# Layer 1's pooled mean taken from the pieces of x and the instance norm's numbers, and taps made during a load in two halves

**Trace summary.** How to read it: one execution, slowest core, us unless ns; L and a number is a source line. 1 busy time by engine, 2 the same in 40 slices (tenths; PEclk the granted TensorE clock), 3 DMA queues, 4 the chain that set the end, 5 groups by cost and what they waited for, 6 DMA issues and landing times. The chain is left out here.

```text
span 8731.1 us, 83167 instructions
## 1 busy us (share of the span) xinstructions
PE 6947.3 (80%) x29716; PEld 4229.0 (48%) x29716; DVE 6740.0 (77%) x10055; ACT 4539.4 (52%) x7040; POOL 1063.7 (12%) x1262
## 2 busy tenths in 40 slices
PE   5777778887779788797787877888877988878779
PEld 3333325653357424663256532565335742466258
DVE  6999779877897868978699777987789786893041
ACT  2455565456545565455753656545654557533421
POOL 1111111111111111111111011111111111110000
PEclk7888889888889889898898988888888988988889
DMA  2222222222221212222122222212222121221110
GB/s 75 75 68 81 62 56 65 54 69 58 55 71 51 72 50 59 71 58 68 49 55 69 66 65 56 65 54 69 58 55 71 51 74 47 63 68 40 33 31 17
DMA packets 195309, 517.67 MB, mean 59 GB/s; under 512 B 16142, under 2 KB 75196, under 8 KB 189212
## 3 DMA queue, kind: packets, MB, share of 16 engines
q1 hardware_dynamic: 194876, 512.11, 21.3%
HBM read 434.20 MB, written 77.86 MB: 59 GB/s over the span
## 5 line engine op out<-in xcount | busy, mean ns | idle before, releaser
L737 DVE TENSOR_TENSOR_SCAN scan_work<-decay,state,scan_work 128x384 f32<-128x384 f32 x2304 | 2210.6, 1000 | 2.4
L775 PE MATMUL psum<-scan_work,ident 128*128 128x384 f32 x3378 | 1536.5, 569 | 534.5 <-DVE scan_work L722 320.9
L767 POOL COPY state<-scan_work 128x2 f32<-128x2 f32 x1152 | 1035.2, 899 | 6609.7 <-DVE scan_work L737 6609.7
L712 DVE TENSOR_TENSOR scan_work<-delta_u,b_and_c 128x768 f32<-128x768 f32 x1152 | 1090.9, 947 | 486.0 <-PE psum L775 311.2
L673 ACT ACTIVATE decay<-delta,A 128x384 f32<-128x384 f32 x2304 | 1206.1, 602 | 344.3 <-DVE scan_work L737 213.3
L775 PEld LDWEIGHTS psum<-scan_work,ident 128*128 128x128 f32 x3378 | 666.6, 215 | 1173.6 <-DVE scan_work L722 410.5
L717 DVE TENSOR_TENSOR scan_work<-scan_work,b_and_c 128x768 f32<-128x768 f32 x1152 | 1100.2, 955 | 38.7 <-POOL state L767 2.0
L1677 PE MATMUL psum<-arena 96*96 96x144 f32 x6016 | 793.1, 291 | 136.3 <-PEq L231 136.3
L1677 PEld LDWEIGHTS psum<-arena 96*96 96x96 f32 x6016 | 774.4, 167 | 204.6 <-issue 182.0
L1445 ACT ACTIVATE arena<-psum,fc1b 128x1104 f32<-128x1104 f32 (+1 forms) x400 | 472.6, 1181 | 349.9 <-PE psum L1412 348.8
L1412 PE MATMUL psum<-arena,fc_tiles 32*128 32x368 f32 (+1 forms) x2400 | 437.5, 618 | 266.8 <-ACT arena L1445 227.6
(11 more groups left out here) (171 smaller groups left out, 9301.1 us busy)
## 6 DMA issues: line engine op xcount, KB each, us to landing
b_and_c<-bc_scratch SPq DMA_DIRECT2D x384, 768.0 KB, 5.1
arena<-w_hat_scratch SPq DMA_DIRECT2D x8, 2304.0 KB, 13.4
arena<-w_minus_scratch SPq DMA_DIRECT2D x40, 432.0 KB, 4.1
fused_scratch<-gates SPq DMA_DIRECT2D x48, 288.0 KB, 2.9
arena<-fused_scratch SPq DMA_DIRECT2D x8, 1728.0 KB, 10.0
arena<-in_x SPq DMA_DIRECT2D x8, 1728.0 KB, 14.1
spec_in_scratch<-arena SPq DMA_DIRECT2D x48, 288.0 KB, 3.8
arena<-spec_out_scratch SPq DMA_DIRECT2D x16, 864.0 KB, 10.0
```

The source lines that it names most:

```text
L712: nc.vector.tensor_tensor(k.hw[:, n % 3, :, :], piece.du[:, m, :].unsqueeze(1).to_broadcast([128, 2, TT]), k.bc[:, p % 2, 0, :, :], ALU.mu ...
L737: nc.vector.tensor_tensor_scan(k.hw[:, n % 3, sub, :], k.a[:, n % DEEP, sub, :], k.hw[:, n % 3, sub, :], k.state[:, at:at + 1], ALU.mult, ...
L767: nc.gpsimd.tensor_copy(k.state[:, m * NS + 2 * p:m * NS + 2 * p + 2], k.hw[:, n % 3, :, TT - 1]).then_inc(kept, 1)
L775: last = nc.tensor.matmul(piece.acc[m][:, 0:TT], k.t["ident"][:], k.hw[:, n % 3, sub, :], start=p == 0 and sub == 0, stop=p == NS // 2 - 1 ...
```

**Old kernel.**

- time, median of 3 runs: 8749.03 us (8735.13 to 8753.6)
- the profiled execution's own time, and its span: 8732.88 us, 8731.1 us
- TensorE matmul busy: 6947.3 us (80%)
- VectorE busy: 6740.0 us (77%)
- ScalarE busy: 4539.4 us (52%)
- granted TensorE clock, mean: 0.869
- VectorE busy from 7030 to 8050 us and from 8050 to 8731 us: 774.08 us, 158.13 us

**Task.**

```python
# layer 0, after the selective scan of every image
fused = einsum(out_c, fuse_w) + fuse_b
m = fused.mean(axis=(2, 3)); v = fused.var(axis=(2, 3))
x = x + (fused - m) * rsqrt(v + EPS)              # instance norm and residual
# layer 1
pooled = x.mean(axis=(2, 3))
t = relu(gamma * (pooled @ w1.T - running_mean) * rsqrt(running_var + EPS) + beta)
wt = (t @ w2.T + b2) * MASK                        # four taps per image and channel are left
x = depthwise_conv(x, wt) + bias
# layers 2 and 3: Fourier filter, channel MLPs, sedenion product (not changed)
```

**Change tried.** Layer 1's pooled mean is no longer taken by a ScalarE pass over the sum of x and the normed image. `finish` gains two ScalarE copies (in place, scaled by 1/L) per piece that sum x over the piece; `instance_norm` gains, on VectorE, the sum over the six pieces and the mean of the normed image, mean * rstd + shift. In `pooled_taps` the two ScalarE passes go, the steps of the taps come first, w2 is loaded ahead of x, x is loaded as two halves, and each of the two sums of x waits for its own half; their due times in the stage go from 0 and .1 to .6 and 1. Two semaphores are merged in `finish` and in `layer_norm`; the latter's hunks are left out here.

```diff
--- before.py
+++ after.py
@@ -473,7 +473,7 @@
 
     def __init__(self, j, x, u, delta, du, bc, acc):
         self.j, self.x, self.u, self.delta, self.du, self.bc, self.acc = j, x, u, delta, du, bc, acc
-        self.bc_out = self.delta_done = self.out_mm = None
+        self.bc_out = self.delta_done = self.out_mm = self.x_mean = None
 
 
 def fetch(k, b, piece, loaded):
@@ -782,11 +782,11 @@
 def finish(k, piece, work):
 
     nc, v = k.nc, k.t["vec384"]
-    (mean_mm, cent, sq, var_mm, root, rstd, z_mm, z_done, norm, affine, gate, out_mm, out, stored) = k.sems(14)
-    piece.out_mm, piece.out, piece.stored = out_mm, out, stored
+    (mean_mm, cent, sq, var_mm, rstd, z_mm, z_done, norm, affine, gate, out_mm, out, stored, x_mean) = k.sems(14)
+    piece.out_mm, piece.out, piece.stored, piece.x_mean = out_mm, out, stored, x_mean
     j, y, sz, fo, rs = piece.j, k.y, k.sz, k.fo, k.y_rstd
     MEAN, VAR, Z, OUT = 0, 1, 2, 2 + ND
-    emptied = [(cent, ND), (root, 1)] + [(z_done, m + 1) for m in range(ND)] + [(out, 1), (out, 2)]
+    emptied = [(cent, ND), (rstd, 1)] + [(z_done, m + 1) for m in range(ND)] + [(out, 1), (out, 2)]
 
     def bank(use):
         return work[use % len(work)]
@@ -832,7 +832,7 @@
         for m in range(ND):
             yield .58 + .02 * m
             if m == 0:
-                dve.wait_ge(rstd, 1)
+                dve.wait_ge(rstd, 2)
                 dve.wait_ge(sq, ND)
             nc.vector.tensor_tensor(y[:, m, :], y[:, m, :], rs, ALU.mult).then_inc(norm, 1)
         for m in range(ND):
@@ -848,13 +848,17 @@
             nc.scalar.activation(sz[:, m, :], y[:, m, :], ACT.Square).then_inc(sq, 1)
         yield .38
         act.wait_ge(var_mm, 1)
-        nc.scalar.activation(rs, bank(VAR)[:, 0:TT], ACT.Ln, bias=k.eps[:]).then_inc(root, 1)
-        act.wait_ge(root, 1)
+        nc.scalar.activation(rs, bank(VAR)[:, 0:TT], ACT.Ln, bias=k.eps[:]).then_inc(rstd, 1)
+        act.wait_ge(rstd, 1)
         nc.scalar.activation(rs, rs, ACT.Exp, scale=-.5).then_inc(rstd, 1)
         for m in range(ND):
             yield .45 + .05 * m
             act.wait_ge(z_mm, m + 1)
             nc.scalar.activation(sz[:, m, :], bank(Z + m)[:, 0:TT], ACT.Silu).then_inc(z_done, 1)
+        yield .6
+        for kc in range(2):
+            part = piece.x[:, kc, 0:TT]
+            nc.scalar.activation(part, part, ACT.Copy, scale=1.0 / L, accum_out=k.x_sums[:, kc, j:j + 1]).then_inc(x_mean, 1)
         for m in range(ND):
             yield .65 + .03 * m
             act.wait_ge(norm, m + 1)
@@ -916,6 +920,13 @@
         dve.wait_ge(root, 1)
         link(nc.vector.reciprocal(k.rs[:, 0:2], k.rs[:, 0:2]))
         nc.vector.scalar_tensor_tensor(shift, k.mv[:, 0, 0:4:2], -1.0, k.rs[:, 0:2], ALU.mult, ALU.mult).then_inc(rstd, 1)
+        dve.wait_ge(ended.x_mean, 2)
+        c.inc(nc.vector.tensor_reduce(k.pool[:], k.x_sums[:], AXX, ALU.add))
+        link(nc.vector.tensor_tensor(k.mv[:, 1, 0:2], k.mv[:, 0, 0:4:2], k.rs[:, 0:2], ALU.mult))
+        dve.wait_ge(rstd, 1)
+        link(nc.vector.tensor_tensor(k.mv[:, 1, 0:2], k.mv[:, 1, 0:2], shift, ALU.add))
+        c.inc(nc.vector.tensor_tensor(k.pool[:], k.pool[:], k.mv[:, 1, 0:2], ALU.add))
+        dve.wait_ge(own, c.n)
 
     def scalar(act):
         yield INSTANCE[2]
@@ -934,14 +945,15 @@
 
 
     nc, t = k.nc, k.t
-    loaded, x1, pooled, t_mm, tvec, w_mm, taps, border, own, w2_in, diagonals = k.sems(11)
+    x_first, x_second, x1, t_mm, tvec, w_mm, taps, border, own, w2_in, diagonals = k.sems(11)
     ready["border"], ready["summed_x"], ready["diagonals"] = (border, 3), (x1, 2), (diagonals, 8)
-    fused = k.fin
+    fused, x_in = k.fin, (x_first, x_second)
 
     def sync(sp):
         yield 0
-        sp.dma_start(k.xres, k.d["x"][b].rearrange("(a p) n -> p a n", p=96)).then_inc(loaded, 16)
         sp.dma_start(k.w2, k.d["w2"]).then_inc(w2_in, 16)
+        for mo in range(2):
+            sp.dma_start(k.xres[:, mo, :], k.d["x"][b].rearrange("(a p) n -> p a n", p=96)[:, mo, :]).then_inc(x_in[mo], 16)
 
     def vector(dve):
         c = Tally(own)
@@ -949,30 +961,23 @@
         def link(ins):
             dve.wait_ge(own, c.inc(ins))
 
-        for mo in range(2):
-            yield .1 * mo
-            if mo == 0:
-                dve.wait_ge(loaded, 16)
-            nc.vector.tensor_tensor(k.x1p[:, mo, 1:H + 1, 1:W + 1], fused[:, mo, :].rearrange("p (r c) -> p r c", c=W),
-                                    k.xres[:, mo, :].rearrange("p (r c) -> p r c", c=W), ALU.add).then_inc(x1, 1)
-
-        yield .6
+        yield .1
         dve.wait_ge(t_mm, 1)
         bn = t["bn"]
         link(nc.vector.tensor_scalar(k.tv[:], k.P[0:48, 0, 0:1], bn[:, 2:3], bn[:, 0:1], ALU.subtract, ALU.mult))
         link(nc.vector.tensor_scalar(k.tv[:], k.tv[:], k.bn_r[:, 0:1], bn[:, 1:2], ALU.mult, ALU.add))
         nc.vector.tensor_scalar(k.tv[:], k.tv[:], 0.0, None, ALU.max).then_inc(tvec, 1)
-        yield .75
+        yield .3
         dve.wait_ge(w_mm, 1)
         nc.vector.tensor_tensor(k.wts[:], k.P[0:96, 1, 0:8], t["b2"][:].rearrange("p a n -> p (a n)"), ALU.add).then_inc(taps, 1)
+        for mo in range(2):
+            yield .6 + .4 * mo
+            dve.wait_ge(x_in[mo], 16)
+            nc.vector.tensor_tensor(k.x1p[:, mo, 1:H + 1, 1:W + 1], fused[:, mo, :].rearrange("p (r c) -> p r c", c=W),
+                                    k.xres[:, mo, :].rearrange("p (r c) -> p r c", c=W), ALU.add).then_inc(x1, 1)
 
     def scalar(act):
-        for mo in range(2):
-            yield .2 + .2 * mo
-            act.wait_ge(x1, mo + 1)
-            nc.scalar.activation(fused[:, mo, :].rearrange("p (r c) -> p r c", c=W), k.x1p[:, mo, 1:H + 1, 1:W + 1],
-                                 ACT.Copy, scale=1.0 / L, accum_out=k.pool[:, mo:mo + 1]).then_inc(pooled, 1)
-        yield .8
+        yield .4
         act.wait_ge(taps, 1)
         for mo in range(2):
             for tap in range(4):
@@ -986,12 +991,11 @@
         nc.gpsimd.memset(k.x1p[:, :, 1:H + 1, W + 1], 0.0).then_inc(border, 1)
 
     def tensor(pe):
-        yield .55
-        pe.wait_ge(pooled, 2)
+        yield 0
         for kc in range(2):
             last = nc.tensor.matmul(k.P[0:48, 0, 0:1], t["w1"][:, kc, :], k.pool[:, kc:kc + 1], start=kc == 0, stop=kc == 1)
         last.then_inc(t_mm, 1)
-        yield .65
+        yield .15
         pe.wait_ge(tvec, 1)
         pe.wait_ge(w2_in, 16)
         for mo in range(2):
...
@@ -1876,6 +1880,7 @@
         k.mv = k.sb("mean_var", [96, 2, WH])
         k.rs = k.sb("rstd_tok", [96, WH])
         k.pool = k.sb("pooled", [96, 2])
+        k.x_sums = k.sb("x_sums", [96, 2, NT])
         k.tv = k.sb("t_vec", [48, 1])
         k.wts = k.sb("tap_weights", [96, 8])
```

More of the change, by code:

```diff
@@ L1085, in layer_norm @@
     nc, rows = k.nc, k.t["rows"]
-    root, rinv, norm, merge = k.sems(4)
+    rstd, norm, merge = k.sems(3)
     if windows is not None:
@@ L1133, in vector @@
         yield .15
-        dve.wait_ge(rinv, 1)
+        dve.wait_ge(rstd, 2)
         if windows is not None:
@@ L1150, in scalar @@
         act.wait_ge(merge, 6)
-        nc.scalar.activation(k.rs[:], k.rs[:], ACT.Ln, bias=k.eps[0:96, :], scale=1.0 / C).then_inc(root, 1)
-        act.wait_ge(root, 1)
-        nc.scalar.activation(k.rs[:], k.rs[:], ACT.Exp, scale=-.5).then_inc(rinv, 1)
+        nc.scalar.activation(k.rs[:], k.rs[:], ACT.Ln, bias=k.eps[0:96, :], scale=1.0 / C).then_inc(rstd, 1)
+        act.wait_ge(rstd, 1)
+        nc.scalar.activation(k.rs[:], k.rs[:], ACT.Exp, scale=-.5).then_inc(rstd, 1)
         if windows is not None:
```

**Predicted.** The prediction took the start of slice 0's masked convolution, which keeps TensorE full, to set the slice's end. Its terms summed as 18 - 11 + 12 = +19 us, giving 8768 us, range 8727 to 8798.

**After the run.** The kernel now needs 0.55% more time.

| | before | after |
|---|---|---|
| time, median (5 runs each) | 8749.03 us (8735.13 to 8757.08) | 8794.23 us (8783.27 to 8798.48) |
| ratio to before, 95% interval | | 1.0055 [1.0041, 1.0068] |
| span of the profiled execution | 8731.1 us | 8793.7 us |

The kernel became 0.55% slower, about 45 us.

The account below looks back on a forecast made before the run.

Parts of the forecast that it names:

- The sum of x moves to the last place ahead of the convolution: Slice 0: the second sum of x comes late, so the masked convolution starts about 2.6 us later; seven images, +18 us.
- Nothing else delays it: Slice 0: unstated assumption that only the moved sums of x delay the masked convolution; no size of its own.
- The last image gains 11 us: Last image, no scan beside it: convolution starts near 8055 instead of 8065.94, 2.5 to 3 us after the load; -11 us.
- The copies: 72 us of ScalarE, one sixth of it exposed, 12 us: `finish`: two ScalarE copies with sums, 1.5 us per piece, 48 pieces, 72 us; one sixth exposed, +12 us.
- The small VectorE steps after the instance norm cost nothing: After the instance norm: small VectorE steps lie beside ScalarE's two passes; about zero.

**Why the prediction had the sign and range right and two of its terms too small.**

The main cause: the new order of slice 0 delays the masked convolution, from 44.1 to 48.9 us after the slice's start in the mean of seven images. With every due time put back and the rest of the change kept, it started at 44.2 us and the ratio to the kernel before fell from 1.0055 to 1.0027, about 25 us. That the late start is what carries this cost is read from the traces; no run delayed the convolution by other means than the due times. The second cause is the 96 copies with sums on ScalarE: added to the kernel before they cost 32 us (1.0038 [1.0025, 1.0051]), taken out of the changed kernel they gave back about 19 us. With both undone, the kernel took 1.0002 [0.9989, 1.0016] of the time before: the ScalarE passes that were saved, the halves of the load and the small VectorE steps together changed nothing that these runs can tell.

The prediction was 8768 us, slower by 19 us; measured were 45 us more, within its range but only 4 us below its upper end. Both causes of the loss stand in its sum, and both cost more than their terms; that the time still fell inside is owed to the width of the range.

- *The sum of x moves to the last place ahead of the convolution, so the convolution starts about 2.6 us later in seven images, 18 us.* The order was read rightly: in the image looked at step by step, TensorE had done everything else ahead of the convolution 45.05 us after the slice's start, the second sum ended at 1955.28 and the convolution started at 1955.38. The size was wrong: the start came 4.3 us later in this image, 4.8 us in the mean. The sum took VectorE's order to be gap-free after the move; in it, VectorE now waited 0.69 and 1.36 us for TensorE's additions of the scan. And TensorE stayed longer at its lower level, 1.2 GHz, behind the late start: the first eight matmuls took 5.41 instead of 3.61 us, 1.8 us more. Slice 0 grew by 42.9 us over seven images in the profiled executions; measured by whole runs, the new due times cost 25 to 27 us (0.28% with the copies, 0.31% without them).
- *Nothing else delays it.* This was not said, but the sum rested on it. It held in the changed kernel. With the sums alone put back early the convolution still started at 49.2 us and the kernel took 1.0068 of the time before. The early taps are a second bound of the same height: behind the two sums, `t_vec` came 5.1 us later, TensorE waited 6.39 us for it ahead of variance matmuls of `finish`, and the z projections, which precede the convolution on TensorE, came as much later. ScalarE waited 14.36 us for the tap weights. The Trainium skill, "PSUM — Partial Sum Buffer", section "Engine vs sequencer instructions", calls the queues of ScalarE, VectorE and GpSimdE strictly first-in, first-out; the trace agrees: the table load ahead of the next step of `finish`, which in the kernel before began 1.2 us before the variance matmuls ended and so does not wait for them, began at 1937.12, right behind the diagonals that had waited for the taps and ended at 1937.10. Single due times of the taps were not put back one by one.
- *The last image gains 11 us.* At the convolution it did: it started 12.69 us after the first load instead of 24.52, and 2.7 us after the second half of x had landed. In the two profiled executions 3.3 us were left at the end (686.3 against 689.7 us from the first load), but that does not show that the rest was lost. From the convolution to the end the kernel before took 665.2 us and the changed kernel 673.7 us; the kernel before with only the copies added, which has the same last image, took 672.3 us, and with every due time put back it was 673.1 us. So this stretch differs by 7 us without an edit in it, and what the earlier start was worth at the end stays open.
- *The copies: 72 us of ScalarE, one sixth of it exposed, 12 us.* Busy were 66.9 us (48.7 + 18.2), and a pair of copies took 1.0 us of the chain, not 1.5: each reading of the sum overlaps the copies beside it. The Trainium skill, "VectorE: DVE Perf Modes", section "The TRN2 errata", has 224 cycles plus one per element at 1.2 GHz for ScalarE from SBUF to SBUF; for 384 elements an estimate of 507 ns, and the trace has 510 ns. The exposed part was 19 to 32 us instead of 12. With the copies added to the kernel before, slice 2 had 1.0 us more directly ahead of the affine step, but grew by 5.8 us: TensorE was at its lower level in two stretches where before it was mostly or wholly at its upper one (granted clock 0.50 instead of 0.91 and 1.00), and there a z projection of four matmuls took 2.93 instead of 1.56 us and 24 matmuls near the slice's end 5.63 instead of 4.14 us. That the copies bring this is shown (with and without them, in both orders); why the low stretches fall there is open.
- *The small VectorE steps after the instance norm cost nothing.* Nothing speaks against it: slice 5, where they stand, differs by 0.4 us over six images.

**What to carry to other kernels.**

Where each engine runs in a fixed order, a step that becomes ready earlier should not be put earlier without need: everything behind it then waits for what it waits for. Before moving a step, look on each engine that it touches for what stands between its old and its new place, and which of these steps is on the chain; undoing one move only may show nothing, when two moves bound the same start. A short step that is "hidden by idle time" should be priced by its place in the chain, not by the engine's busy share: ScalarE was busy 52% of the time, and 67 us of copies still cost 19 to 32 us. And a slice of one profiled execution shows where a step waits; what an edit is worth is better read from whole runs.

**What was not expected of the hardware.**

Where the stretches of lower TensorE clock fall moved single slices by as much as the edits did. With every due time put back and the copies kept, TensorE's and VectorE's steps in one slice 0 stood within half a microsecond of the kernel before for the first 152 us, and still the slice ended 4.8 us later: from there on the granted clock was 0.50 for 13.5 us (2057.1 to 2070.6), where before it was 1.00 (2052.6 to 2066.1). The copies' 1.0 us in slice 2 became 5.8 us in the same way. Over the whole kernel the same 29716 matmuls were busy 77.6 us longer, at a mean granted clock of 0.861 instead of 0.869.
